# Loading the input in pieces ahead of the state-space stage, and expert weights and numbers earlier in the experts stage

## The diff under test

The setup stage no longer loads the input. The state-space stage loads it in four pieces of eight tiles: the first ahead of the weights, the other three behind them, and `out_w` last, with a semaphore of its own. VectorE computes statistics and coefficients of the first eight tiles, then the constants, and only then those of the other 24 tiles; ScalarE waits for these (`coef_rest`) before it takes the second sequence's coefficients.

In routing the padding stores wait for their own addresses alone (`pads_known`), and the first two blocks' weights are loaded in the routing stage, behind the padding stores, into memory that the tensor `dealt` held. The barrier that cleared the semaphores between routing and experts is gone. In the experts stage there are four row buffers instead of two, the weights of block j+2 are asked for as soon as the up-projection of block j is done and ahead of the rows of block j+4, and TensorE reads the expert's number of block j-1 ahead of the up-projection of block j. TensorE's loop has four blocks in its body instead of two.

```diff
-def setup(nc, A, X, ident, identb):
+def setup(nc, ident, identb):
 
     with Stage(nc, "setup") as st:
-        x_loaded, zeroed, made = st.sem("x_loaded"), st.sem("zeroed"), st.sem("made")
+        zeroed, made = st.sem("zeroed"), st.sem("made")
         block = st.block()
-
-        @block.sync
-        def _(sp):
-            sp.dma_start(X[:, :, :], A["x"].rearrange("(n p) d -> p n d", p=P)).then_inc(x_loaded, 16)
-            sp.wait_ge(x_loaded, 16)
...
+    FIRST, XC = 8, 4
...
-        loaded, consts, a_exp = sem("loaded"), sem("consts"), sem("a_exp")
+        x_loaded, loaded, out_w_loaded = [sem(f"x_loaded{c}") for c in range(XC)], sem("loaded"), sem("out_w_loaded")
+        consts, a_exp, coef_rest = sem("consts"), sem("a_exp"), sem("coef_rest")
...
         loads = [(in_w, "in_w"), (conv_w, "conv_w"), (brow, "brow"), (one0, "one0"), (a_log, "A_log"), (ln_w, "ln_w"),
-                 (ln_b, "ln_b"), (in_b, "in_b"), (xp, "xp"), (dtp_w, "dtp_w"), (Dw, "D"),
-                 (out_w, "out_w")]
+                 (ln_b, "ln_b"), (in_b, "in_b"), (xp, "xp"), (dtp_w, "dtp_w"), (Dw, "D")]
...
+            def load_x(c):
+                sp.dma_start(X[:, c * NT // XC:(c + 1) * NT // XC, :],
+                             A["x"][c * NT // XC * P:(c + 1) * NT // XC * P, :].rearrange("(n p) d -> p n d", p=P)
+                             ).then_inc(x_loaded[c], 16)
+
+            load_x(0)
             for dst, name in loads:
                 sp.dma_start(whole(dst), A[f"mb_{name}"]).then_inc(loaded, 16)
+            for c in range(1, XC):
+                load_x(c)
+            sp.dma_start(whole(out_w), A["mb_out_w"]).then_inc(out_w_loaded, 16)
...
                 if g == F_COEF and not (type(i) is int and i == ITER - 1):
                     after(act, base_ready, i)
+                    act.wait_ge(coef_rest, 1)
                     nc.scalar.activation(act_pad[:, :], Dw[:, 0:1], ACT.Identity)
                     nc.scalar.activation(cf[1 - k][:, :, :], coef[:, bass.ds(i * TT + TT, TT), :],
                                          ACT.Identity).then_inc(cf_ready, 1)
...
-            layer_norm_stats(nc, ch, X, NT, stats, mv, pad)
-            inverse_root(nc, ch.link, mv, NT, veps, guess, tmp, r1)
-            ch.link(nc.vector.tensor_tensor(tmp[:, :], r1[:, :], r1[:, :], ALU.mult))
-            ch.link(nc.vector.tensor_tensor(mv2[:, :, 1], mv[:, :, 1], tmp[:, :], ALU.mult))
-            inverse_root(nc, ch.link, mv2, NT, veps, guess, tmp, r2)
-            ch.link(nc.vector.tensor_tensor(coef[:, :, 0], r1[:, :], r2[:, :], ALU.mult))
-            ch.mark(nc.vector.scalar_tensor_tensor(out=coef[:, :, 1], in0=mv[:, :, 0], scalar=-1.0, in1=coef[:, :, 0],
-                                                   op0=ALU.mult, op1=ALU.mult))
-            ch.mark(nc.vector.tensor_scalar(coef[:, :, 2], r1[:, :], 1.0, None, ALU.add))
-            ch.link(nc.vector.scalar_tensor_tensor(out=coef[:, :, 3], in0=mv[:, :, 0], scalar=-1.0, in1=r1[:, :],
-                                                   op0=ALU.mult, op1=ALU.mult))
-            ch.mark(nc.vector.tensor_copy(cf[0][:, :, :], coef[:, 0:TT, :]))
+            def norm_of(lo, hi):
+
+                m, m2, v, g, w, ra, rb, co = (x[:, lo:hi] for x in (mv, mv2, veps, guess, tmp, r1, r2, coef))
+                n = hi - lo
+                layer_norm_stats(nc, ch, X[:, lo:hi, :], n, stats[:, lo:hi, :], m, pad)
+                inverse_root(nc, ch.link, m, n, v, g, w, ra)
+                ch.link(nc.vector.tensor_tensor(w, ra, ra, ALU.mult))
+                ch.link(nc.vector.tensor_tensor(m2[:, :, 1], m[:, :, 1], w, ALU.mult))
+                inverse_root(nc, ch.link, m2, n, v, g, w, rb)
+                ch.link(nc.vector.tensor_tensor(co[:, :, 0], ra, rb, ALU.mult))
+                ch.mark(nc.vector.scalar_tensor_tensor(out=co[:, :, 1], in0=m[:, :, 0], scalar=-1.0, in1=co[:, :, 0],
+                                                       op0=ALU.mult, op1=ALU.mult))
+                ch.mark(nc.vector.tensor_scalar(co[:, :, 2], ra, 1.0, None, ALU.add))
+                ch.link(nc.vector.scalar_tensor_tensor(out=co[:, :, 3], in0=m[:, :, 0], scalar=-1.0, in1=ra,
+                                                       op0=ALU.mult, op1=ALU.mult))
+
+            dve.wait_ge(x_loaded[0], 16)
+            norm_of(0, FIRST)
+            nc.vector.tensor_copy(cf[0][:, :, :], coef[:, 0:TT, :]).then_inc(cf_ready, 1)
             dve.wait_ge(loaded, NLOAD)
             for m in range(MC):
                 for j in range(K):
@@ -478,7 +491,10 @@
             nc.vector.tensor_scalar(in_w[:, :, INNER:], in_w[:, :, INNER:], 0.5, None, ALU.mult)
             dve.wait_ge(a_exp, 1)
             nc.vector.tensor_scalar(a[:, :, :], neg_a[:, :, :], -1.0, None, ALU.mult).then_inc(consts, 1)
-            nc.vector.memset(pad[:, :], 0.0).then_inc(cf_ready, 1)
+            for c in range(1, XC):
+                dve.wait_ge(x_loaded[c], 16)
+            norm_of(FIRST, NT)
+            nc.vector.memset(pad[:, :], 0.0).then_inc(coef_rest, 1)
 
...
                 if t == T_OUT:
                     pe.wait_ge(y_ready, (i + 1) * MC)
+                    pe.wait_ge(out_w_loaded, 16)
                     for r in range(TT):
                         nc.tensor.matmul(ps_out[:, r, :], one0[R_OUT, 0:P], brow[R_OUT, 0:D], start=True, stop=False)
                         for m in range(MC):
...
-            sp.wait_ge(at_ready, 1)
+            sp.wait_ge(pads_known, 1)
             for e in range(E):
                 at = sp.value_load(pad_at[0:1, e:e + 1], min_val=0, max_val=E * REGION - P)
                 sp.dma_start(rows[bass.ds(at, P), :], padding[:, :]).then_inc(padded, 16)
+            sp.wait_ge(at_ready, 1)
+            for j in range(2):
+                e = sp.value_load(expert[0:1, j:j + 1], min_val=0, max_val=E - 1)
+                sp.dma_start(w1[j][:, :, :].rearrange("p (a c) f -> p a c f", a=1),
+                             A["moe_w1"][:, bass.ds(e, 1), :, :]).then_inc(w1_loaded[j], 16)
             sp.wait_ge(padded, 16 * (E + 2))
...
             link(nc.vector.tensor_tensor(padf[:, :], total[:, :], region[:, 0:E], ALU.add))
-            link(nc.vector.tensor_copy(pad_at[:, :], padf[:, :]))
+            nc.vector.tensor_copy(pad_at[:, :], padf[:, :]).then_inc(pads_known, 1)
             link(nc.vector.tensor_scalar(tiles[:, :], total[:, :], 1.0 / P, (P - 1) / (2.0 * P), ALU.mult, ALU.add))
...
-        w1 = [sb(f"w1{k}", [P, DC, DF]) for k in range(2)]
         b1, b2, g2, be2 = small
         b1_slot = sb("b1_slot", [P, 2, FC])
-        got, yT = [sb(f"got{k}", [P, W]) for k in range(2)], sb("yT", [P, D])
+        got, yT = [sb(f"got{k}", [P, W]) for k in range(RING)], sb("yT", [P, D])
...
+        QUADS = (SLOTS - 3) // RING
+        assert 2 + RING * QUADS == SLOTS - 1
+
+        def quads(eng, body):
+
+            with eng.Fori(0, QUADS) as jj:
+                for m in range(RING):
+                    body(jj * RING + m + 2, m % 2, (m + 3) % RING, jj + 1 + (m > 0), jj * 2 + 2 + m // 2)
+
...
-            def fetch(j, k):
+            def fetch(j):
                 at = sp.value_load(row_at[0:1, j:j + 1], min_val=0, max_val=E * REGION)
-                sp.dma_start(got[k][:, :], rows[bass.ds(at, P), :]).then_inc(y_loaded[k], 16)
-
-            def fetch_w1(j, k):
+                sp.dma_start(got[j % RING][:, :], rows[bass.ds(at, P), :]).then_inc(y_loaded[j % RING], 16)
+
+            def fetch_w1(j):
                 e = sp.value_load(expert[0:1, bass.ds(j, 1)], min_val=0, max_val=E - 1)
-                sp.dma_start(w1[k][:, :, :].rearrange("p (a c) f -> p a c f", a=1),
-                             A["moe_w1"][:, bass.ds(e, 1), :, :]).then_inc(w1_loaded[k], 16)
-
-            fetch(0, 0)
-            fetch_w1(0, 0)
-            fetch(1, 1)
-            fetch_w1(1, 1)
-
-            def refetch(j, k):
-                sp.wait_ge(y_turned, j + 1)
-                sp.wait_ge(base_ready, j + 1)
-                sp.wait_ge(token_ready, j + 1)
-                fetch(j + 2, k)
+                sp.dma_start(w1[j % 2][:, :, :].rearrange("p (a c) f -> p a c f", a=1),
+                             A["moe_w1"][:, bass.ds(e, 1), :, :]).then_inc(w1_loaded[j % 2], 16)
+
+            for j in range(RING):
+                fetch(j)
+            for j in range(SLOTS - 2):
                 sp.wait_ge(h_ps, j * 2 + 2)
-                fetch_w1(j + 2, k)
-
-            for j in range(SLOTS - 2):
-                refetch(j, j % 2)
+                fetch_w1(j + 2)
+                if j + RING < SLOTS:
+                    sp.wait_ge(y_turned, j + 1)
+                    sp.wait_ge(base_ready, j + 1)
+                    sp.wait_ge(token_ready, j + 1)
+                    fetch(j + RING)
...
                 e = pool.value_load(expert[0:1, j:j + 1], min_val=0, max_val=E - 1)
-                pool.wait_ge(y_loaded[k], (j // 2 + 1) * 16)
+                pool.wait_ge(y_loaded[q], (j // RING + 1) * 16)
```

(47 more changed lines are left out.)

## The computation

```python
x = x + state_space(layer_norm(x))   # which itself begins with a second layer norm:
    mu = mean(hidden); var = mean((hidden - mu) ** 2)
    hn = (hidden - mu) / sqrt(var + 1e-05) * ln_w + ln_b
    x, gate = split(hn @ in_w.T + in_b)
    ...
# cross-attention, quantized feed-forward, self-attention, cross-attention
...
y = layer_norm(x + mha(x))
idx = argmax(y @ Wg.T)               # one expert of 8 for each token
for e in range(8):
    h = relu(y @ W1[e] + b1[e])      # 256 -> 1024
    out = out + (idx == e) * (h @ W2[e] + b2[e])
z = layer_norm(y + out)
```

## The kernel as it stood

| | |
|---|---|
| time, median of 3 runs | 3570.31 us (3567.51 to 3571.73) |
| the profiled execution | 3594.25 us, span 3592.5 us, mean granted clock 0.878 |
| busy: TensorE, VectorE, ScalarE, GpSimd | 84%, 65%, 46%, 32% |
| input load (`X<-in_x_dram`) | 4096 KB, 14.0 us from issue to landing |
| weight load of a block (`experts_w<-in_moe_w_dram`) | 39 loads of 1024 KB, median 5.6 us |
| down-projection (L2859), TensorE | 624 matmuls, 144.3 us busy, 12.5 us idle ahead of them, of it 12.3 us "issue" |
| two successive down-projections begin at | 3402.98 and 3410.81 us |
| 41 to 3190 us (between the two ends) | TensorE busy 2658.22 us, granted clock 0.87 |
| 3400 to 3500 us (experts) | TensorE busy 95.39 us, granted clock 1.00, GpSimd 63.67, VectorE 49.81, ScalarE 31.63 |

### Its profile

One profiled execution on the slowest core, in us unless ns is written; L12 is line 12 of the kernel. 1 busy time (PEld: TensorE's weight loads), 2 busy tenths in 40 slices (PEclk: granted clock), 3 DMA queues, 4 the chain that ended last, 5 costly groups with the idle time before them and its releaser, 6 DMA issues. The chain is left out here.

```text
span 3592.5 us, 60160 instructions
## 1 busy us (share of the span) xinstructions
PE 3001.2 (84%) x21562; PEld 2137.5 (59%) x21563; DVE 2317.3 (65%) x5340; ACT 1660.7 (46%) x3106; POOL 1140.9 (32%) x772
## 2 busy tenths in 40 slices
PE   3888888888868999477589999999979978986997
PEld 2656566666645776244355555555556756876886
DVE  3899898989873444599756666666234435653444
ACT  2666666666642333254314545554324435632332
POOL 1777877777860000000000000000010002234665
PEclk9888888898977999698769999999678988968999
DMA  3121212121102000100011111111021220034553
GB/s 122 48 95 48 94 47 94 47 85 56 64 36 72 15 15 10 46 1 1 23 21 20 20 20 20 20 20 20 1 66 30 51 51 17 1 152 152 183 178 136
DMA packets 59668, 197.30 MB, mean 55 GB/s; under 512 B 12559, under 2 KB 36879, under 8 KB 49463
## 3 DMA queue, kind: packets, MB, share of 16 engines
q1 hardware_dynamic: 54167, 179.91, 15.9%
q0 software_dynamic: 5280, 14.44, 1.1%
HBM read 153.46 MB, written 15.36 MB: 47 GB/s over the span
## 5 line engine op out<-in xcount | busy, mean ns | idle before, releaser
L354 POOL TENSOR_TENSOR mamba_u<-mamba_dtx,mamba_bc 128x1024 f32<-128x1024 f32 x256 | 598.2, 2357 | 128.3 <-PE mamba_ps_y L606 128.1
L439 ACT ACTIVATE mamba_ps_decay<-mamba_dt,mamba_a 128x256 f32<-128x256 f32 x1024 | 427.0, 464 | 182.5 <-DVE mamba_hc L516 130.3
L507 DVE TENSOR_TENSOR_SCAN mamba_ps_decay<-mamba_ps_decay,mamba_u 128x1024 f32<-128x1024 f32 x192 | 439.3, 2288 | 0.0
L1760 ACT ACTIVATE self_prob<-self_ps_t 128x1024 f32<-128x1024 f32 x256 | 255.4, 1022 | 215.8 <-DVE self_ps_t L1869 171.8
L1987 PE MATMUL self_ps_s<-self_qk 16*128 16x256 f32 x1968 | 302.8, 428 | 54.5 <-DVE self_top L1858 47.8
L2013 PE MATMUL self_ps_t<-self_qk 20*128 20x256 f32 x2048 | 314.1, 431 | 1.8 <-ACT self_prob L1760 1.8
L1858 DVE CUSTOM_DVE_ANT_0 self_sums<-self_ps_s,self_bias 128x256 f32<-128x256 f32 x492 | 179.3, 420 | 157.1 <-PE self_ps_s L1987 143.2
L1292 DVE TENSOR_REDUCE cross_top<-cross_ps_s 128x8 f32<-128x960 f32 x128 | 148.1, 1157 | 199.9 <-PE cross_ps_s L1423 199.9
L1698 POOL TENSOR_TENSOR self_ao<-self_part 128x512 f32<-128x512 f32 x16 | 20.4, 1275 | 800.7 <-DVE self_part L1886 800.7
L1987 PEld LDWEIGHTS self_ps_s<-self_qk 16*128 16x128 f32 x1968 | 180.8, 198 | 152.2 <-DVE self_top L1858 94.0
L606 PE MATMUL mamba_ps_y<-ident,mamba_hc 128*128 128x128 f32 x1536 | 201.9, 283 | 78.0 <-DVE mamba_hc L516 78.0
(11 more groups left out here) (423 smaller groups left out, 6405.8 us busy)
## 6 DMA issues: line engine op xcount, KB each, us to landing
mamba_bc<-mamba_rows SPq DMA_DIRECT2D x32, 2048.0 KB, 9.2
experts_w<-in_moe_w_dram SPq DMA_DIRECT2D x39, 1024.0 KB, 5.6
self_qk<-self_stage SPq DMA_DIRECT2D x128, 96.0 KB, 3.8
cross_q<-cross_q SPq DMA_DIRECT2D x32, 224.0 KB, 2.8
experts_got<-rows SPq DMA_DIRECT2D x39, 128.5 KB, 2.3
X<-in_x_dram SPq DMA_DIRECT2D x1, 4096.0 KB, 14.0
cross_q<-cross_topT SPq DMA_DIRECT2D x256, 2.0 KB
scratch<-X SPq DMA_DIRECT2D x16, 256.0 KB, 6.8
```

The lines of the kernel that those rows point to most:

```text
L354: nc.gpsimd.tensor_tensor(u[:, g % NU, :, :], dtx[k][:, m:m + 1, :].broadcast_to([P, Q, N]), bc[k][:, Q * q:Q * (q + 1), :], ALU.mult).the ...
L439: ins = nc.scalar.activation(decay_of(g)[:, s, :], dt[k][:, m, :], ACT.Exp, scale=a[:, m, Q * q + s:Q * q + s + 1])
L507: nc.vector.tensor_tensor_scan(flat(h_of(g)), flat(decay_of(g)[:, :, :]), flat(u[:, g % NU, :, :]), 0.0, ALU.mult, ALU.add).then_inc(h_rea ...
L1760: nc.scalar.activation(prob[n % RING][:, 2 - 2 * e:4 - 2 * e, :, :].rearrange("p j a n -> p j (a n)"), ps_t[1 - e][:, :, :], ACT.Exp).then ...
```

## Forecast, written ahead of the run

Chains of waits at three places were taken to bound the change, with TensorE setting the experts' pace, about 95% busy. Terms 18 + 9 + 9 = 36 us off 3570.3 gave about 3534 us, range 3520 to 3549.

## Timing with the edit

Run time went down by 1.3%.

The changed kernel took 3525.74 us (median of 4 runs, 3523.50 to 3528.16), the kernel before beside it 3571.02 us: a ratio of 0.9866 with a 95% interval of 0.9836 to 0.9896, 45 us less. The profiled execution of the changed kernel took 3527.36 us, its span is 3525.1 us, the mean granted clock 0.885 (before 0.878).

A forecast was written before the change was run, and what follows sets the result against it.

The forecast's parts named there:

- The start: State-space stage's start: begins at about 2.5 us, ScalarE starts at about 22.4 instead of 40.66; about 18 us go.
- From routing to experts: Between routing and experts: padding stores about 5.5 us earlier, weights land under them, clearing barrier gone; about 9 us go.
- The experts stage: Experts: expert's number read a block ahead hides behind queued matmuls, winning 9 of 12.5 us of gaps ahead of down-projections.
- the limit that the forecast named: Experts stage: ScalarE's wait for VectorE's bias is left as it is, so only 9 of 12.5 us are taken.
- The rival: Stages between: shifted schedule deepens clock dips, 1.6% over 3149 us gives back 50 us, about 3584 us; chance of slower 0.01.

## Afterwards

### Why the time was right, and why one of its reasons was wrong

The forecast was 3534 us (3520 to 3549), 36 us less than before; the kernel took 3525.74 us, 45 us less. **The main cause is that three stretches became shorter, by 18.4, 5.8 and 14.7 us in the traces, 38.9 us together:** the start, which no longer waits for the whole input and for all its statistics; the change from routing to experts; and the 39 blocks of the experts stage, whose length fell from 7.92 to 7.53 us with four row buffers and the weights asked for ahead of the rows. At equal granted clock (a fit of 57 executions of six kernels, 2.84 us for 0.001 of clock) the gain is 37.9 us with a standard error of 1.6, which is this sum. The other 7 us of the measured 45 go with the clock: the four runs of the changed kernel had 0.885 to 0.887, while 22 later runs of the kernel before had 0.874 to 0.887, 0.881 in the mean. Which part of the program gave them is not shown. That the forecast's sum of 36 us came so near is in part luck: one step was 3.2 us too large, another 5.7 us too small and for the wrong reason.

**The start: right, in mechanism and size.** The step was: the first megabyte is there at about 8 us, eight tiles' statistics take a quarter of the time, ScalarE starts at about 22.4 us instead of 40.66, and the other 24 tiles fit behind before VectorE is wanted. Measured: VectorE starts on the data at 7.87, ScalarE's first row comes at 22.26, and VectorE's first piece of the pipeline at 44.38, after 5.3 us of waiting for ScalarE. With the new start alone the kernel was 18.7 us faster than before at equal clock, for a forecast of 18.

**From routing to experts: right in kind, too large.** The step gave 9 us, for padding stores that start 5.5 us earlier, weights that land under them, and a barrier less; measured were 5.8. The padding stores did start as early as forecast, 1.2 us after their addresses instead of 7.0, and the first up-projection no longer waited for weights. What the step left out is that the two weight loads, 2 MB, stand in the same queue ahead of the first rows: the rows were in use 5.4 us after their issue instead of 2.0, so that the wait moved from weights to rows. With the second block's weights put behind the first block's rows, the rows were in use 2.1 us after their issue and the stretch fell from 20.0 to 17.2 us. The Trainium skill, DMA: Bandwidth & Descriptors, section "Queues, rings and completion order", says that each DMA engine consumes the descriptors of one ring in order; by that rule the rows' descriptors are taken up behind those of the weights, and the traces agree (5.4 us behind 2 MB, 2.1 us with one of the two megabytes gone).

**The experts stage: the size too small, the reason wrong.** The step took 9 of 12.5 us of issue gaps ahead of the down-projection (idle time for which the profile shows no wait) as won by reading the expert's number a block earlier, and said that four row buffers only take GpSimd's token off the path of the weight loads. The token is the column of row numbers that GpSimd copies out of a block's row buffer; the load queue waits for this copy before it fills the buffer again. Measured were 14.7 us, and the runs turn the reason round:

- With the read put back to where it was and all else changed, the block took 7.52 us, as with the early read: in the changed kernel the early read is worth nothing.
- With four row buffers (and TensorE's loop of four blocks), but the read as late and the weights asked for as late as before, the block took 7.73 us and the gaps were gone. With the loop of four blocks alone it took 7.92 us with 25 gaps, with the new start alone 7.91 us with all 26. By exclusion, the row buffers opened what had set the block; four buffers alone were not tried, and what also differed in that run, the first blocks' weights loaded in routing and all weights in other memory, was not tried alone either.
- What had set it was a closed round through two row buffers: rows are loaded, transposed, the expert's number is read, the down-projection, the layer norm on VectorE, scaling and store on GpSimd, which only then empties the row buffer for the next load. In the trace of before it closes in 15.78 us, two blocks of 7.89. The gap that the profile calls "issue" was the last piece of it: the rows landed shortly before their transposition, and the number's read, which stands behind that transposition in TensorE's instructions, then had no queued matmuls to hide behind. That this is how the gap arises is read from the timing and not shown (3.53 us from the rows' issue to the down-projection as the mean of 26 cases, 3.38 to 4.09, of which the load itself takes 2.3); that the gap goes away in the run with four row buffers and the late read is measured.
- Reading early alone does shorten the round, by taking the read out of it: 7.78 us a block, 6.2 us of the stage, 5.5 us of the whole at equal clock. With the four buffers and weights first in place the same early read adds nothing (7.53 us against 7.52), so the two gains don't add: both take away the same gaps.
- Behind that round stood a second one, that of the weights, which were asked for behind the same token. With four row buffers, and the weights still asked for late, TensorE waited 12 times, 8.2 us, for weights. Asking for them first brought the block from 7.73 to 7.52 us; in the kernel before, with two row buffers, asking for them first brought nothing (7.96 us).

Now blocks of 7.24 and 7.84 us alternate, from one down-projection's start to the next, and the profile shows TensorE waiting for ScalarE's ReLU ahead of the up-projection, and ScalarE waiting 58.5 us in all for the bias that VectorE copies. This is the limit that the forecast named; that it sets the longer blocks is read from the trace and was not tried.

**The rival was wrong.** It said that a shifted schedule might deepen the dips of the clock between the two ends. With the start alone, which shifts everything behind it by 18 us, ten executions had a mean granted clock of 0.8815, 22 of the kernel before 0.8812, and the median was 15.8 us lower (3558.14 against 3573.91): in the mean no dip was deepened. Between executions of the same kernel before the clock went from 0.874 to 0.887, far more than the shift moved it.

### What to carry to other kernels

A gap that a profile calls "issue", ahead of one instruction and of varying length, may be the end of a closed round through a buffer and not the cost of the instruction in front: measure the time from the load's issue to the start of the work. If it is steady and hardly longer than the load itself (3.5 us, with 2.3 us to land), the buffer's round may set the pace, and a run with more buffers can tell. Steadiness alone says nothing: in the changed kernel the same time was 17.1 to 17.4 us, and TensorE did not wait for rows. Removing one limit pays only as far as the next one (7.92, 7.73, 7.52 us here), and two parts of a change that take away the same gaps don't add, so each is to be tried with the other present and absent. When loads are moved ahead, count what now stands before the small load that is needed first.

The Trainium skill (Perfetto Trace Analysis, section "Optimization Strategy") says that consistent bubbles on the engine that should be saturated can mean too few buffers for the next tile. The runs agree for TensorE: 26 gaps of 12.3 us in all with two row buffers, none ahead of its down-projection matmuls with four, the read and the weight loads being as late in both.

### What the runs showed of the hardware

The same program on the same core took 3561 to 3598 us, with a mean granted TensorE clock of 0.886 to 0.875 of full speed. In the changed kernel's trace the clock was 0.50 (its lower level, 1.2 GHz) in the 20 us between the padding addresses and the first up-projection, in which TensorE worked 0.69 us, and 1.00 (2.4 GHz) from 3240 to 3440 us in the experts stage, in which it was busy 98% of the time. Over 57 executions the time followed this clock with 2.84 us for 0.001, and what was left scattered by 2.7 us; the medians of four and of 22 executions could not have told 38 from 45 us. A read of a number into a TensorE register cost nothing measurable in the changed kernel, where TensorE has matmuls queued (block of 7.52 or 7.53 us with the read at either place). In the kernel before there were 26 gaps of 0.2 to 0.7 us behind this read, and none on the matmuls with the read moved ahead of the up-projection; that a wait for rows just ahead of the read is what laid it bare is read from the timing.
